# One mask product with a two-block output per PSUM bank in a causal attention kernel

## The chip, the cores and the metric

The kernel runs on all 8 cores of one Trainium2 chip. Each core computes one eighth of the rows of the output. The metric is the device time in microseconds of the slowest core.

## The reference

One decoder layer over a sequence of 1024 rows of 512 values, in float32:

```python
x = x + layernorm(attention(layernorm(x), Wq, Wk, Wv, Wo))
x = x + layernorm(ffn(layernorm(x), gate, up, down))      # silu(gate) * up, int weights with scales
# attention: 32 heads of 16, 8 key heads (4 query heads share one), RoPE
logits = einsum('bhqd,bhkd->bhqk', q, k) / sqrt(16)
logits = where(causal, logits, min)                       # the mask that this case is about
out = einsum('bhqk,bhkd->bhqd', softmax(logits), v)
```

## The kernel before

**Division of the work.** Core c takes the 128 rows c, c+8, c+16, ... as queries. Keys and values of all 1024 rows are computed on every core. The keys are cut into 8 tiles of 128 rows, the core's own queries into 8 blocks of 16 rows; block b of the queries needs key tiles 0 to b. Only in tile b the mask cuts through block b. With 4 query heads to a key head, a block has 4 x 16 = 64 columns (`QW`).

**Stages.** First come the norms, the projections, RoPE and the transposes of keys and queries (to about 43 us of the profiled execution). Then the attention phase, group by group of the 8 key heads (`g`), and last the output projection, the norms and the feed-forward part. TensorE, ScalarE, VectorE and GpSimd each follow a list of steps written out in `schedule()` (lines 84 to 223); each engine does its list strictly in order and semaphores tie them.

**The steps of the attention phase, for a group g.**
- "S" (lines 1026 to 1043): the scores with the queries as rows, in three parts, into two PSUM tiles `score` of two banks each. VectorE adds a mask and takes the row maximum in one instruction (line 795), and so frees the tile again. A score product waits until VectorE is done with the one two parts earlier (`max_ready`).
- "MP" on VectorE (lines 801, 803) splits the maximum in a high and a low part, "M" on TensorE (line 1056) transposes it, and ScalarE copies it into two rows of `qT` (line 656), so that the next scores come out with the maximum already subtracted.
- "ST" (lines 1057 to 1067): the scores once more, transposed, with the keys as rows, in float32. They take five banks, described by `ST_BANKS` (lines 54 to 60). Each entry of a bank is (key tile, first query block, column where its product begins, column of the block that the mask cuts). Banks 0 and 3 hold one key tile, banks 1, 2 and 4 hold two. After the one or two products of the keys the mask is added by a further product: the stationary operand is `late_sb[:, 0:P]` (16 rows of late keys with -1e30 or 0), the moving one `late_sb[:, P:P+QW]` (four identities of 16), both bf16. It is added to the 64 columns at `valid`, once for each key tile of the bank. The columns are 0; 0 and 448; 0 and 384; 0; 64 and 256.
- ScalarE takes the exponential of the bank into `prob` (line 664, "exp" below) and releases it. "M" and "ST" steps take the three banks `SHIFTED` (line 71) in turn; a step waits for the read of the step three turns earlier (`shifted_read`, line 1049).
- "PV" (lines 1069 to 1080) multiplies the probabilities of four groups with the values, 4 instructions of 32 columns of the array for each key tile. Those of the first four groups run between the steps of groups 3 and 4, those of the last four at the end of the phase.
- "WARM" steps multiply `no_data` and write a bank that nobody reads. Between its maxima VectorE has "LOOK" steps (line 812) over weights of the feed-forward part.

All matmuls of the kernel except the transposes are recorded at line 957, so the tile names tell them apart: those that read `late_sb` are the mask's. The order of TensorE's steps around the change, for a middle group g, is: S(g+1, 2), M(g), ST(g-1, 3), ST(g-1, 4), S(g+1, 1), ST(g, 0), ST(g, 1), S(g+2, 3), ST(g, 2); in the list for groups 3 and 4 PV steps stand behind ST(3, 2), ST(3, 4), and ST(4, 2).

Of the kernel before, what the change touches and what calls it, by code (L numbers as in the profile page):

```python
# [21 lines left out]
P = 128  # L22
# [9 lines left out]
QW = GQ * 16  # L32
# [210 lines left out]
def decoder_layer(nc, x, x_own, w_kv, w_q, wo, ffn_gu, ffn_down, gate_scale, up_scale, down_scale, mask_s, late_key,  # L243
                  ident, rope_k, rope_q, out):
    es = ExitStack()
    with es:
# [708 lines left out]
        def _(pe):  # L955
# [25 lines left out]
            for item in PE_STEPS:  # L981
                kind = item[0]
                if kind == "WARM":
                    pe.wait_ge(const_ready, 1)
                    if item[2] == TURNED[0]:
                        pe.wait_ge(xlo_ready, len(SEQ))
                    keep_clock(item[1], item[2])
                elif kind == "XT":
                    s = item[1]
                    if s == 0:  # L990
                        pe.wait_ge(ident_loaded, 16)
                    pe.wait_ge(xn_ready, s + 1)
                    if s >= 2:
                        pe.wait_ge(xlo_ready, s - 1)
                    transposed(bank[TURNED[s % 2]], lambda k: xn[:, s % 2, P * k:P * (k + 1)]).then_inc(xt_done, 1)
                elif kind == "PJ":
                    s = item[1]
                    pe.wait_ge(xhi_ready, s + 1)
                    if s == OWN_AT:
                        pe.wait_ge(wq_lo_ready, HT)  # L1000
                    elif SEQ[s] >= 2:
                        pe.wait_ge(proj_read, TILE_STEP[SEQ[s] - 2] + 1)
                    if s == 0:
                        pe.wait_ge(wkv_lo_ready, 2)
                    w_hi, w_lo = (wq_hi, wq_lo) if s == OWN_AT else (wkv_hi, wkv_lo)
                    product_of_high(proj_bank(s), lambda k: xT_hi[:, s % 2, k], lambda k: w_hi[:, k], lambda k: w_lo[:, k], range(HT))
                    pe.wait_ge(xlo_ready, s + 1)
                    product_of_low(proj_bank(s), lambda k: xT_lo[:, s % 2, k], lambda k: w_hi[:, k], range(HT)).then_inc(proj_done, 1)
                elif kind == "KT":
                    t = item[1]  # L1010
                    pe.wait_ge(klo_ready, t + 1)
                    if t == 0:
                        pe.wait_ge(const_ready, 5)
                    if t == TT - 1:
                        pe.wait_ge(xlo_ready, len(SEQ))
                    elif t:
                        pe.wait_ge(kT_ready, t)
                    transposed(keys_bank(t), lambda a: k_st[:, t % 2, 2 * a:2 * a + 2].rearrange("p g d -> p (g d)").bitcast(F32)).then_inc(kt_done, 1)
                elif kind == "QT":
                    pe.wait_ge(xlo_ready, len(SEQ))  # L1020
                    pe.wait_ge(proj_read, len(SEQ))
                    for a in range(len(QT_BANK)):
                        if a % 2 == 0:
                            pe.wait_ge(qlo_ready, a // 2 + 1)
                        transposed(bank[QT_BANK[a]], lambda h: q_st[:, 8 * a + 2 * h:8 * a + 2 * h + 2].rearrange("p h d -> p (h d)").bitcast(F32)).then_inc(qt_done, 1)
                elif kind == "S":
                    _, g, part = item
                    k = S_AT[item]
                    pe.wait_ge(kT_ready, 2 * part + 2)
                    if k >= 2:  # L1030
                        pe.wait_ge(max_ready, k - 1)

                    used = [at for at in QE_ACT + QE_DVE if at == (g // 2, g % 2) or k == QT_BANK[at[0]] // 2]
                    if set(used) & set(QE_ACT):
                        pe.wait_ge(q_act_ready, max(QE_ACT.index(at) + 1 for at in used if at in QE_ACT))
                    if set(used) & set(QE_DVE):
                        pe.wait_ge(q_dve_ready, max(QE_DVE.index(at) + 1 for at in used if at in QE_DVE))
                    pe.wait_ge(zeros_ready, 2)
                    for qb, col in SCORE_PARTS[part]:
                        for a in range(0, 2 * P * (qb + 1), BANK):  # L1040
                            z = min(a + BANK, 2 * P * (qb + 1))
                            op = mm(score[k % 2][:, col + a:col + z], qT[:, g, P * qb:P * (qb + 1)], kT[:, g // 2, a:z], True, True)
                    op.then_inc(s_done, 1)
                elif kind in ("M", "ST"):
                    g, turn = item[1], SHIFTED_AT[item]
                    o = bank[SHIFTED[turn % 3]]

                    if turn >= 3:
                        pe.wait_ge(shifted_read, turn - 2)
                    elif turn == 0:  # L1050
                        pe.wait_ge(xlo_ready, len(SEQ))
                        pe.wait_ge(proj_read, len(SEQ))
                    if kind == "M":
                        pe.wait_ge(mlo_ready, MP_AT["MP", g] + 1)
                        for qb in range(QB):
                            op = nc.tensor.transpose(o[0:2, P * qb:P * (qb + 1)], m_hl[:, g, qb].bitcast(F32), ident_sb[:])  # L1056
                    else:
                        b = item[2]
                        if b == 0:
                            pe.wait_ge(shifted_read, SHIFTED_AT["M", g] + 1)  # L1060
                        for n, (j, first, col, _) in enumerate(ST_BANKS[b]):
                            mm(o[:, col:col + QW * (HB - first)], kT[:, g // 2, P * j:P * (j + 1)], qT[:, g, QW * first:HB * QW], n == 0, False)

                        if turn == 1:
                            pe.wait_ge(late_ready, 1)
                        for n, (_, _, _, valid) in enumerate(ST_BANKS[b]):
                            op = mm(o[:, valid:valid + QW], late_sb[:, 0:P], late_sb[:, P:P + QW], False, n == len(ST_BANKS[b]) - 1)
                    op.then_inc(shifted_done, 1)
                elif kind == "PV":
                    _, u, b = item  # L1070
                    pe.wait_ge(shifted_read, SHIFTED_AT["ST", CG * u + CG - 1, b] + 1)
                    if b == 0:
                        pe.wait_ge(o_ready, u) if u else pe.wait_ge(const_ready, 7)
                    for j, _, _, valid in ST_BANKS[b]:
                        at = PROB_AT[b] + valid - ST_FIRST[b]
                        cols = slice(at, at + QW * (HB - j))
                        for c in range(CG):
                            op = mm(bank[OUT_BANK][VW * c:VW * (c + 1), QW * j:HB * QW], v_sb[:, j, CG * u + c],
                                    prob[:, c, cols], j == 0, b == SB - 1 and j == ST_BANKS[b][-1][0])
                    op.then_inc(pv_done, 1)  # L1080
                elif kind == "B":
                    u = item[1]
                    pe.wait_ge(o_ready, u + 1)
                    pe.wait_ge(max_ready, N_S)
                    transposed(bank[2 * u], lambda k: o_sb[:, u, P * k:P * (k + 1)]).then_inc(ot_done, 1)
                elif kind == "AX":
                    pe.wait_ge(atn_ready, NU)
                    transposed(bank[1], lambda k: at_n[:, k].rearrange("p u d -> p (u d)")).then_inc(ax_done, 1)
                elif kind == "WO":
                    pe.wait_ge(ahi_ready, 1)  # L1090
                    pe.wait_ge(wo_lo_ready, GQ)
                    product_of_high(bank[3], lambda h: at_hi[:, h], lambda h: wo_hi[:, h], lambda h: wo_lo[:, h], range(GQ))
                    pe.wait_ge(alo_ready, 1)
                    product_of_low(bank[3], lambda h: at_lo[:, h], lambda h: wo_hi[:, h], range(GQ)).then_inc(wo_done, 1)
                elif kind == "MOST":
                    pe.wait_ge(most_ready, 1)
                    nc.tensor.transpose(bank[0][0:1, 0:P], w_most[:], ident_sb[:]).then_inc(turned_ready, 1)
                elif kind == "LARGE":
                    pe.wait_ge(flag_ready, 1)
                    large = pe.value_load(large_w[0:1, 0:1], min_val=0, max_val=1)  # L1100
# [133 lines left out]
```

## Time and profile before

| | us |
|---|---|
| median of 3 runs | 127.78 (127.4 to 128.33) |
| the profiled execution's own time | 127.69 |
| its span, first to last instruction, slowest core (5) | 125.8 |
| spans of the eight cores | 123.7 to 125.8 |
| TensorE busy in the span | 104.1 |
| VectorE busy | 95.4 |
| ScalarE busy | 69.2 |

The span leaves out 1.9 us that lie around the first and the last instruction. Busy times count an instruction from its start to its end; TensorE's instructions overlap, so busy time is the union of them. PE is TensorE, PEld its weight loads, DVE VectorE, ACT ScalarE, POOL GpSimd.

### The profile page before, as it was taken

What the parts mean: (1) busy time and instruction counts of PE and PEld (TensorE: products, weight loads), DVE (VectorE), ACT (ScalarE), POOL (GpSimd) and SP (SyncE); (2) the same over time, 40 slices, a digit from 0 to 9 for tenths busy, and PEclk for the clock granted to TensorE, in tenths of its full rate; (3) what the DMA queues carried; (4) which work ended last, traced back from release to release, by engine and by line L of the source; (5) the groups of instructions that cost most, each with busy time, mean ns of one, the idle gap of its engine ahead of it and who ended that gap; (6) DMA issues with size and microseconds to landing.
All of it is one profiled execution on the core that took longest, in us unless ns stands there. A gap on an engine that the chain in (4) does not pass through costs nothing.

```text
span 125.8 us, 2122 instructions; the slowest of 8 cores (123.7 to 125.8 us)
## 1 busy us (share of the span) xinstructions
PE 104.1 (83%) x708; PEld 75.1 (60%) x708; DVE 95.4 (76%) x215; ACT 69.2 (55%) x137; POOL 41.7 (33%) x74
## 2 busy tenths in 40 slices
PE   5528958889888798959999998997995999999910
PEld 2117857769776435737745686644542688889800
DVE  5568499994986999999999689996597243637462
ACT  4142757665688997939854299868760122215100
POOL 7741679898569019960000000000004500000020
PEclk9997699999999999999999999999999999999996
DMA  5999999899999999995000000000000000000002
GB/s 116 218 320 269 314 296 253 230 300 334 357 318 346 346 345 326 359 365 191 23 0 0 0 0 5 0 3 0 5 0 0 5 8 0 0 0 0 0 0 83
DMA packets 3900, 18.04 MB, mean 143 GB/s; under 512 B 688, under 2 KB 1456, under 8 KB 2992
## 3 DMA queue, kind: packets, MB, share of 16 engines
q0 software_dynamic: 720, 11.01, 27.2%
q1 hardware_dynamic: 3168, 6.87, 19.1%
q8 instruction: 7, 0.11, 0.3%
q14 instruction: 5, 0.04, 0.1%
HBM read 17.62 MB, written 0.26 MB: 142 GB/s over the span
## 4 chain that ended last, share of the span: by engine, by line
PE 49%; DVE 29%; DMA 8%; issue 5%; ACT 4%; SPq 2%; DVEq 0%; POOL 0%; ACTq 0%
PE bank L957 27%; PE score L957 15%; DMA x_sb<-x 8%; DVE score L795 8%; DVE stats L721 3%; PE score L973 3%; DVE xT_lo L779 3%; SPq L473 2%; DVE xn L752 2%; DVE wq_lo L761 2%; PE bank L1056 2%; PE bank L973 2%; DVE looked_dve L812 2%; DVE k_st L775 1%; DVE m_hl L801 1%
## 5 line engine op out<-in xcount | busy, mean ns | idle before, releaser
L524 POOL TENSOR_TENSOR rstd<-var_eps,expo 128x1 f32<-128x1 f32 x12 | 7.8, 650 | 67.4 <-DVE var_eps L729 67.3
L795 DVE CUSTOM_DVE_ANT_0 score<-score,mask_sb 128x512 f32<-128x512 f32 (+3 forms) x32 | 25.7, 845 | 2.0 <-PE score L957 1.9
L664 ACT ACTIVATE prob<-bank 128x512 f32<-128x512 f32 (+2 forms) x40 | 19.8, 557 | 5.2 <-PE bank L957 4.7
L957 PE MATMUL score<-kT,qT 128*128 128x512 f32 (+1 forms) x48 | 15.3, 399 | 1.2 <-issue 0.9
L957 PE MATMUL bank<-qT,kT 128*128 128x512 f32 (+3 forms) x64 | 16.0, 339 | 0.2 <-ACT qT L656 0.2
L957 PE MATMUL bank<-no_data 128*128 128x512 bf16 x45 | 13.5, 418 | 2.7 <-issue 1.4
L957 PEld LDWEIGHTS bank<-qT,kT 128*128 128x128 f32 x64 | 10.6, 191 | 3.2 <-ACT prob L664 1.5
L973 PE MATMUL bank<-ident_sb,xn 128*128 128x128 f32 x36 | 6.3, 301 | 7.5 <-DVE xn L752 6.1
L973 PEld LDWEIGHTS bank<-ident_sb,xn 128*128 128x128 f32 x36 | 4.1, 149 | 9.9 <-DVE xn L752 8.1
L957 PEld LDWEIGHTS score<-kT,qT 128*128 128x128 f32 x48 | 7.3, 190 | 4.0 <-issue 3.7
L677 ACT ACTIVATE looked<-w_gu_first 128x1024 bf16<-128x1024 f32 x9 | 9.5, 1057 | 0.2
L957 PE MATMUL bank<-prob,v_sb 128*32 128x448 f32 (+7 forms) x128 | 9.0, 410 | 0.0
L957 PE MATMUL bank<-late_sb 128*128 128x64 bf16 x64 | 8.8, 200 | 0.0
L721 DVE BATCH_NORM_STATS2 stats<-x_sb 128x6 f32<-128x512 f32 x8 | 5.5, 687 | 4.3 <-DMA x_sb<-x 4.3
L957 PEld LDWEIGHTS bank<-no_data 128*128 128x128 bf16 x45 | 3.9, 105 | 7.9 <-issue 5.4
L618 ACT CAST xT_hi<-bank 128x512 fp32r<-128x512 f32 x9 | 5.3, 587 | 5.4 <-PE bank L973 5.2
L812 DVE CUSTOM_DVE_ANT_0 looked_dve<-w_down 128x1024 bf16<-128x1024 f32 x7 | 8.1, 1222 | 0.0
L656 ACT CAST qT<-bank 2x512 fp32r<-2x512 f32 x8 | 4.6, 575 | 5.3 <-PE bank L1056 5.2
L692 ACT ACTIVATE gate_sb<-gate_sb,rstd 128x512 f32<-128x512 f32 (+1 forms) x4 | 2.7, 670 | 7.3 <-DVE gate_sb L875 7.2
L957 PE MATMUL bank<-w_gu_first,x2T_hi 128*128 128x512 f32 x24 | 6.7, 399 | 0.0
L779 DVE TENSOR_TENSOR xT_lo<-bank,xT_hi 128x512 fp32r<-128x512 f32 x9 | 6.2, 684 | 0.5 <-ACT xT_hi L618 0.4
L957 PE MATMUL bank<-w_gu_first,x2T_lo 128*128 128x512 f32 x24 | 6.5, 390 | 0.0
(140 smaller groups left out, 244.0 us busy)
## 6 DMA issues: line engine op xcount, KB each, us to landing
w_gu_first<-ffn_gu POOLq DMA_DIRECT2D x3, 2048.0 KB, 17.0
w_down<-ffn_down POOLq DMA_DIRECT2D x1, 3584.0 KB, 21.3
x_sb<-x SPq DMA_DIRECT2D x8, 256.0 KB, 9.5
wq_raw<-w_q SPq DMA_DIRECT2D x1, 1024.0 KB, 8.8
wo_raw<-wo SPq DMA_DIRECT2D x1, 1024.0 KB, 13.9
w_gu_last<-ffn_gu POOLq DMA_DIRECT2D x1, 1024.0 KB, 12.2
gate_sc<-gate_scale SPq DMA_DIRECT2D x1, 896.0 KB, 10.1
wkv_raw<-w_kv SPq DMA_DIRECT2D x1, 512.0 KB, 4.8
```

The lines of the kernel that those rows point to most:

```text
L524: nc.gpsimd.tensor_tensor(rstd[:, slot:slot + 1], var_eps[:, slot:slot + 1], expo[:], ALU.pow).then_inc(rstd_ready, 1)
L618: nc.scalar.copy(xT_hi[:, s % 2].rearrange("p k q -> p (k q)"), bank[TURNED[s % 2]][:]).then_inc(xhi_ready, 1)
L656: nc.scalar.copy(qT[first:first + 2, g], bank[SHIFTED[turn % 3]][0:2]).then_inc(shifted_read, 1)
L664: nc.scalar.activation(prob[:, g % CG, PROB_AT[b]:PROB_AT[b + 1]], bank[SHIFTED[turn % 3]][:, ST_FIRST[b]:ST_FIRST[b] + ST_WIDTH[b]], ACT. ...
L677: nc.scalar.activation(looked[:, 0:width], look_at(LOOKS[k]).bitcast(F32), ACT.Square, accum_out=squares[:, k:k + 1]).then_inc(look_ready, 1)
L692: nc.scalar.activation(gate_sb[:, n % 2, 0:width], gate_sb[:, n % 2, 0:width], ACT.Silu, scale=rstd[:, RES:RES + 1]).then_inc(silu_ready, 1)
L721: nc.vector.bn_stats(stats[:, slot], src).then_inc(stats_ready, 1)
L779: nc.vector.tensor_tensor(xT_lo[:, s % 2].rearrange("p k q -> p (k q)"), bank[TURNED[s % 2]][:], xT_hi[:, s % 2].rearrange("p k q -> p (k ...
L795: op = nc.vector.tensor_tensor_reduce(sc, sc, mask_sb[:, S - width:S], 1.0, -3 * BIG, ALU.add, ALU.max, rowmax[:, g, qb:qb + 1])
L812: nc.vector.tensor_tensor_reduce(looked_dve[:, k % 2], piece, piece, 1.0, 0.0, ALU.mult, ALU.max, squares[:, at:at + 1]).then_inc(dve_look ...
L957: return nc.tensor.matmul(o, l, r, start=start, stop=stop)
L973: op = nc.tensor.transpose(b[:, P * k:P * (k + 1)], source(k), ident_sb[:])
```

## The change

In an "ST" step the mask of a bank with two key tiles is added by one product in place of two. Its output pattern has two blocks of 64 columns, as far apart as the two cut blocks are (448, 384 and 192 columns), and its moving operand is the same 64 columns read twice, by a step of zero. For a bank with one key tile the product stays as it was. The flag that closes the accumulation goes to the one product.

```diff
                         if turn == 1:
                             pe.wait_ge(late_ready, 1)
-                        for n, (_, _, _, valid) in enumerate(ST_BANKS[b]):
-                            op = mm(o[:, valid:valid + QW], late_sb[:, 0:P], late_sb[:, P:P + QW], False, n == len(ST_BANKS[b]) - 1)
+                        own_keys = [valid for *_, valid in ST_BANKS[b]]
+                        apart = own_keys[-1] - own_keys[0]
+                        if apart:
+                            cols = o[:, own_keys[0]:own_keys[0] + apart + QW].rearrange("p (n c) -> p n c", c=QW)[:, ::apart // QW]
+                            op = mm(cols, late_sb[:, 0:P], late_sb[:, P:P + QW].unsqueeze(1).broadcast_to([P, 2, QW]), False, True)
+                        else:
+                            op = mm(o[:, own_keys[0]:own_keys[0] + QW], late_sb[:, 0:P], late_sb[:, P:P + QW], False, True)
                     op.then_inc(shifted_done, 1)
```

## Rows read from the trace of the kernel before

**Rows 1.** The page: busy us (share of the span), instructions, and busy tenths in 40 slices
```profile
PE 104.1 (83%) x708; PEld 75.1 (60%) x708; DVE 95.4 (76%) x215; ACT 69.2 (55%) x137; POOL 41.7 (33%) x74
...
PEclk9997699999999999999999999999999999999996
```

**Rows 2.** The tile late_sb: count, duration ns min/median/max, first and last start
```profile
L957 PEld LDWEIGHTS bank<-late_sb x64: 95/96/102, 49.5 to 83.0; 128*128 128x128 bf16 x64
L957 PE MATMUL bank<-late_sb x64: 193/203/207, 49.5 to 83.1; 128*128 128x64 bf16 x64
```

**Rows 3.** Stretches of the attention phase, core 5: busy time of each engine, granted clock
```profile
core 5: us, PE busy (x) PEld busy (x) DVE busy (x) ACT busy (x) POOL busy (x), PEclk, DMA share, GB/s
49.40:55.90 6.50, 5.16 (x38) 3.87 (x37) 6.43 (x14) 4.71 (x9) 5.96 (x5) 1.00 1.00 343
55.90:60.60 4.70, 4.63 (x36) 3.68 (x36) 4.63 (x13) 3.54 (x7) 0.00 (x0) 1.00 0.58 207
60.60:73.10 12.50, 12.50 (x123) 7.67 (x120) 10.46 (x27) 6.80 (x15) 0.00 (x0) 1.00 0.00 1
73.10:78.30 5.20, 4.69 (x37) 3.74 (x37) 5.06 (x17) 5.06 (x11) 0.00 (x0) 1.00 0.01 3
78.30:87.20 8.90, 7.97 (x95) 4.58 (x95) 8.50 (x16) 6.99 (x15) 0.00 (x0) 1.00 0.00 1
sum 37.80, PE 34.96 PEld 23.54 DVE 35.08 ACT 27.10 POOL 5.96; mean PE 6.99 PEld 4.71 DVE 7.02 ACT 5.42 POOL 1.19
```

**Rows 4.** Waits between 60.6 and 73.1 us: total, times, longest
```profile
DVE score L795 <- PE score L957: 1.9, 4, 1.1
```

**Rows 5.** The chain that ended last: start us, us, what
```profile
55.97 0.60 PE bank L1056 x4
...
73.05 0.70 DVE score L795
...
78.28 0.61 PE bank L1056 x4
```

**Rows 6.** Timeline around the pair at 60.46, and four transposes of maxima
```profile
59.51 0.60 PE L1056 MATMUL bank<-ident_sb,m_hl 128*2 128x128 f32 x4
...
60.43 0.14 DVE L795 DVE_READ_ACCUMULATOR2_ANT rowmax<- 128x1 f32 x1
...
60.46 0.23 PE L957 MATMUL bank<-late_sb 128*128 128x64 bf16 x2
...
60.67 0.59 PE L957 MATMUL score<-kT,qT 128*128 128x512 f32 x2
```

**Rows 7.** Timeline around the pair at 61.69
```profile
61.68 0.12 PEld L957 LDWEIGHTS bank<-late_sb 128*128 128x128 bf16 x2
61.69 0.23 PE L957 MATMUL bank<-late_sb 128*128 128x64 bf16 x2
61.73 0.30 PEld L957 LDWEIGHTS score<-kT,qT 128*128 128x128 f32 x2
61.75 0.70 PE L957 MATMUL score<-kT,qT 128*128 128x512 f32 x2
```

**Rows 8.** Timeline around the single product at 61.33
```profile
61.33 0.20 PE L957 MATMUL bank<-late_sb 128*128 128x64 bf16 x1
61.33 0.31 PEld L957 LDWEIGHTS bank<-qT,kT 128*128 128x128 f32 x2
...
61.37 0.48 PE L957 MATMUL bank<-qT,kT 128*128 128x448 f32 x2
```

**Rows 9.** The chain: 32 products of 512 columns in a row
```profile
98.79 7.57 PE bank L957 x32
```

**Rows 10.** Timeline around the pair at 62.53, ahead of products of the shape 128*32
```profile
62.52 0.12 PEld L957 LDWEIGHTS bank<-late_sb 128*128 128x128 bf16 x2
62.53 0.23 PE L957 MATMUL bank<-late_sb 128*128 128x64 bf16 x2
...
62.69 0.16 PEld L957 LDWEIGHTS bank<-prob,v_sb 128*32 128x32 f32 x8
```

**Rows 11.** Timeline of the tail
```profile
79.52 2.34 ACT L664 ACTIVATE prob<-bank 128x320 f32<-128x320 f32 x5
...
80.83 0.42 PEld L973 LDWEIGHTS score<-ident_sb,o_sb 128*128 128x128 f32 x4
```

**Rows 12.** TensorE by form: the transposes of the maxima, mean ns of one
```profile
L1056 PE MATMUL bank<-ident_sb,m_hl 128*2 128x128 f32 x32 | 4.8, 272 | 1.7 <-DVE m_hl L803 1.7
```

**Rows 13.** The stretch with the lowest granted clock, columns as in rows 3
```profile
10.00:20.00 10.00, 7.87 (x52) 7.13 (x50) 7.94 (x20) 5.70 (x14) 5.91 (x13) 0.83 0.96 293
```

**Rows 14.** Timeline: TensorE's longest gap in the phase
```profile
54.93 0.59 PE L957 MATMUL score<-kT,qT 128*128 128x512 f32 x2 [0.91 <-issue]
```

## The prediction

> **What bounds the kernel now.** I read the page's busy shares first, then the waits of the attention phase, the chain that ended last, the same phase cut into stretches, and last the timeline around single mask products. TensorE is the busiest engine (83% of the span) with VectorE close behind at 76%, and the granted clock is at full level from the second quarter of the span on [rows 1]. The products that the change touches all run between 49.5 and 83.1 us and number 64 [rows 2]. That phase is a race of two engines. Between 49.4 and 60.6 VectorE is busy 11.06 of 11.2 us; between 60.6 and 73.1 TensorE is busy 12.50 of 12.50 and VectorE only 10.46; from 73.1 to 78.3 VectorE leads again with 5.06 of 5.2; after 78.3 neither is full, and VectorE's work there is largely the look over weights that no product of the phase waits for [rows 3]. The waits say the same: VectorE's max over the scores waits for TensorE's score products four times, 1.9 us in all, and all of it between 60.6 and 73.1 [rows 4]. The chain passes from VectorE to TensorE at 55.97, back to VectorE at 73.05, and to TensorE after 78.15 [rows 5]. So a shorter TensorE program is paid for only from about 60.6 to 73.05 and in parts of the tail up to 87 us. Before 60.6 the gain is swallowed by VectorE: the score product after the pair at 60.46 starts at 60.67 and not at once, because VectorE frees the score bank only around 60.6 [rows 6].
>
> **The change, part by part.** Of the five banks of a group, banks 1, 2 and 4 hold two key tiles, so 3 x 8 groups = 24 products go and 24 weight loads with them: 64 products become 40, of which 24 are twice as wide (128 columns). Nothing else is moved; semaphores, banks, exps and the order of the work stay. The number of columns streamed is the same.
>
> What is one of the removed ones worth? Its duration of 0.20 us [rows 2] is latency, mostly pipelined: the pair at 61.69 lasts 0.23 together, so the second starts 0.03 after the first, and the next product starts 0.06 after the first (61.69 to 61.75; 0.07 at other pairs) [rows 7]. After a single one it starts 0.04 later (61.33 to 61.37) [rows 8]. More telling are the weight loads: the float32 load that follows a single mask product begins in the same hundredth (61.33), that after a pair 0.05 later (61.68 to 61.73) [rows 7, 8]. Such a load takes 0.19 us, two of them 0.30 or 0.31, so they follow each other at 0.11 to 0.12, more than the 64 or 128 bf16 columns take. I read this as: the large product behind a mask waits for its float32 weights, and that load can't begin before the last mask product of the pair has its own. With one product in place of two the load begins 0.05 earlier, and the wider product's extra columns run beneath it. 128 columns take about 0.06: 32 products of 512 columns took 7.57 us, 0.237 each, a quarter of that 0.059 [rows 9]. So at a pair with a float32 load of the full array behind it the gain is between 0 (if the columns alone set the pace) and 0.06 (the whole distance from the pair to what follows); I take 0.04, just under the shift of the loads.
>
> The Trainium skill speaks against more than that (TensorE: Matmul & The Clock Gate, section "Wait — 56ns, not 53.3ns?"): matmuls that follow each other start N / 2.4 GHz plus about 2.5 ns apart, so by it two of 64 columns (58.3 ns) and one of 128 (55.8 ns) differ by 2.5 ns, an estimate from that page; all 24 would be 0.06 us and the sum no change. The 0.03 between the starts of a pair agrees with it [rows 7].
>
> It isn't paid everywhere. Three of the six pairs in the TensorE-bound stretch (62.53, 65.08, 69.89) have a product with probabilities behind them, which uses another shape of the array (128*32). There the next load starts not 0.05 but 0.17 after the pair's first load (62.52 to 62.69), just ahead of the modelled end of the pair at 62.76 [rows 10]: it waits for the array to drain. A merged product ends where the pair ended (0.20 plus 0.03 for 64 more columns), so I give these nothing. The others in that stretch (61.68, 68.16, 72.35) are paid. In the tail after 78.3 there are four: those at 79.23 and 80.34 have a product behind them that waits for ScalarE to free its bank (ScalarE runs five exps without a gap from 79.52 to 81.86 [rows 11]), the one at 83.03 has a product of the other shape behind it, and the one at 80.79 is followed at once by transposes (load at 80.83) and counts. The completion of a bank moves by nothing, again 0.20 + 0.03, so ScalarE gets no bank earlier except through the products that start earlier. The remaining 14 pairs lie under VectorE's full stretches and cost and bring nothing; if that cover were gone they would bring 0.04 each, 0.56 us.
>
> Sum: 4 x 0.04 = 0.16 us off the path. VectorE has 1.9 us of waits for TensorE to give back [rows 4], so nothing is late behind these. The profiled execution's own time is 127.69 us, its span 125.8 and 1.9 around it that the change doesn't touch; 127.69 - 0.16 = 127.53. The median of the runs is 0.09 above that execution, so the forecast is 127.6 us. A measurement of this kernel can tell about 1% from no change, 1.3 us; this is 0.1%.
>
> **The rivals.**
> (a) Nothing at all is gained: the columns alone set the pace, or the two-block pattern is carried out as two products after all. For it: equal columns, and 0.03 between the starts of a pair is what 64 columns need by [rows 9]. Against it: the float32 load that starts 0.05 later behind a pair. 127.8 us.
> (b) TensorE sets the pace of the whole phase, the waits on VectorE being only the visible half of a cycle in which a faster TensorE also feeds VectorE earlier. Then 24 x 0.04 = 0.96 us, 126.8; at the upper price of 0.06 it is 1.44 us, 126.3. For it: TensorE is busy 34.96 of 37.8 us in the phase. Against: VectorE has 35.08 of the same [rows 3], and has no gap before 60.6 in which it waits for a product.
> (c) Slower: the two-block output, with a source read twice by a step of zero, doesn't stream at full rate. Its place is each of the 24 products. Transposes, the nearest row with 128 columns, start 0.11 apart (four in 0.60, one 0.27) [rows 6, 12]: at that price a merged product costs 0.11 in place of 0.07 for the pair, and 10 of them in the TensorE-bound stretch and the tail give 0.4 us, 128.2. If it isn't pipelined at all and takes its 0.20, it is 0.13 each, 1.3 us on the path, 129.1 us; from there on VectorE's stretches are TensorE's as well and the price grows to 24 x 0.13 = 3.1. It decides from about 0.18 a product. For it: no product in the trace has such an output. Against it: the rate of every other product follows its columns.
> (d) The clock: 0.83 granted between 10 and 20 us means about 1.7 us of full-speed work lost there, while the attention phase runs at 1.00 throughout [rows 3, 13]. Should the less busy TensorE fall back once, that is 1.7 us, 129.5. Against it: the gap of 0.9 us before 54.93 is far longer than anything that the change opens, and the clock stayed [rows 3, 14].
>
> **How the numbers follow.** The forecast (0.05 to 0.3 us gained) has 0.74, (a) 0.12, (b) 0.07, (c) 0.05, (d) 0.02. The likeliest gives 127.6 us. Below, the range reaches (b)'s 126.8; above, the mild form of (c) at 128.2 with a tenth for the scatter of the median: 126.8 to 128.3 us. Faster by over 1% needs (b) near its upper price or a lucky median, 0.05; slower by over 1% needs (c) without pipelining or (d), 0.05; within 1% the rest, 0.90.
>
> **What would show it.** In the changed kernel's profile: 40 products from the mask's tile, 16 of 64 columns and 24 of 128, the latter at about 0.23 us. The float32 load behind a merged product starts within 0.01 of the mask's own load, as behind a single one; the large product after it ends 0.04 earlier. VectorE's waits for the score products between 60 and 73 us fall from 1.9 by about 0.1, and the start of the transposes of the last maxima (78.28) moves forward by 0.1 or so, the last chain piece of TensorE by 0.04 more. It is wrong if the waits of VectorE on TensorE don't change though the loads move, if a merged product lasts well over 0.23 or delays what follows by over 0.11, if the phase shrinks by more than 0.5 us, or if a granted clock under 1.00 appears between 50 and 87 us.

## The result and the profile after

The changed kernel takes 132.85 us (median of 10 runs) beside 127.79 us for the kernel before in the same comparison: the ratio is 1.043, with an interval of 1.039 to 1.047. The forecast was 127.6 us and a range of 126.8 to 128.3. The change makes the kernel 4.3% slower, and not by anything that it does in the attention phase.

There it does nearly what was forecast. The mask's tile, answering to [rows 2], core 5:

```profile
L957 PEld LDWEIGHTS bank<-late_sb x40: 95/96/99, 48.8 to 81.7; 128*128 128x128 bf16 x40
L957 PE MATMUL bank<-late_sb x40: 203/230/233, 48.8 to 81.8; 128*128 128x128 bf16 x24, 128*128 128x64 bf16 x16
```

40 products, 24 of them with 128 columns and 0.23 us long. The timeline around the product that replaced the pair at 61.69 [rows 7]:

```profile
60.49 0.10 PEld L957 LDWEIGHTS bank<-late_sb 128*128 128x128 bf16 x1
60.50 0.23 PE L957 MATMUL bank<-late_sb 128*128 128x128 bf16 x1
60.50 0.31 PEld L957 LDWEIGHTS score<-kT,qT 128*128 128x128 f32 x2
60.54 0.71 PE L957 MATMUL score<-kT,qT 128*128 128x512 f32 x2
```

The float32 load behind it starts in the next hundredth (60.49 to 60.50), where it started 0.05 later behind a pair. The waits between 59.4 and 71.9 us, the same stretch of the work as in [rows 4], fell by a tenth:

```profile
DVE score L795 <- PE score L957: 1.8, 4, 1.1
```

The chain has the phase's beginning and end. From the transposes of the third group's maxima to the copy of the last output there are 85.27 - 54.78 = 30.49 us; before, 86.55 - 55.97 = 30.58 ([rows 5], and the copy in the next fence but one). So the phase gained 0.09 us. The loss lies behind it. The chain of core 5 in the changed kernel, start and length in us:

```profile
54.78 0.60 PE bank L1056 x4
...
85.27 0.59 ACT o_sb L668
...
93.28 1.08 PE bank L957 x5
94.36 4.66 issue
99.02 1.03 PE bank L957 x2
100.05 0.85 PE score L973 x4
100.90 9.92 PE bank L957 x35
```

And the same places in the kernel before, core 5:

```profile
86.55 0.60 ACT o_sb L668
...
94.61 1.08 PE bank L957 x5
95.69 1.39 issue
97.08 0.60 PE bank L957 x2
97.68 0.44 PE score L973 x4
```

"issue" is time in which TensorE waited for nothing that the profile shows. Here it stands between the last clock-keeping products ahead of the flag and the first two behind it. In the program there is only one thing between them: TensorE waits for the flag for large weights, loads it, compares it, and jumps over the code for large weights (`with pe.If(large > 0): feed_forward(True)`, else `feed_forward(False)`, lines 1172 to 1175 of the kernel before). That took 1.39 us, and now 4.66. On the eight cores it was 1.38 to 1.62 us before and is 4.23 to 5.18 after. VectorE isn't late with the flag: it has written it when the piece begins, in both kernels, on core 2 of the changed kernel at 94.38 + 0.13 = 94.51 us, with the piece from 94.55:

```profile
94.38 0.13 DVE L850 TENSOR_SCALAR large_w<-most 1x1 int32<-1x1 f32 x1
```

The rest of the loss is the clock. Core 5, the slowest of this profile, lies on the half of the chip that was granted less clock in this execution than the other (0.907 on core 5), so core 2 is read instead. Its busy times by stretch in the changed kernel (the columns are those of [rows 3], the granted clock is the number behind POOL's):

```profile
89.00:94.00 5.00, 4.80 (x22) 2.90 (x23) 4.46 (x11) 3.17 (x6) 0.78 (x2) 1.00 0.00 0
94.00:99.00 5.00, 0.55 (x3) 0.05 (x1) 1.93 (x6) 0.00 (x0) 2.33 (x3) 0.92 0.02 3
99.00:104.00 5.00, 4.79 (x14) 3.20 (x15) 0.69 (x1) 0.59 (x1) 0.00 (x0) 0.50 0.02 3
104.00:109.00 5.00, 5.00 (x22) 4.08 (x21) 1.44 (x2) 0.72 (x1) 0.00 (x0) 0.90 0.01 2
```

And in the kernel before, core 2:

```profile
94.00:99.00 5.00, 3.58 (x18) 1.98 (x17) 2.79 (x7) 0.59 (x1) 2.52 (x3) 1.00 0.01 3
99.00:104.00 5.00, 5.00 (x24) 4.13 (x23) 1.84 (x3) 0.72 (x1) 0.00 (x0) 1.00 0.02 5
```

TensorE did almost nothing from 94 to 99 us, and from 99 to 104 the granted clock was 0.50, the lower of its two levels (1.2 GHz); before it never left 1.00 there. On core 2 the sum is: the gap 4.67 - 1.39 = 3.28 us; from its end to the first split of the new activations (`x2T_lo`, line 843) 2.55 us in place of 1.69, so 0.86 at the lower clock; and from there to the end of the feed-forward part 22.79 in place of 21.17, so 1.62. Together 5.76 us, less the 0.1 us gained. The spans of core 2 differ by 5.5 us (130.4 and 124.9); the medians, each of the slowest core, by 5.06.

That the clock follows the gap can be read within one execution: in kernel a2 below four cores have the long gap and four the short one. Between 95 and 105 us the granted clock of the four with the short gap is 1.00, that of the other four 0.67 to 0.84 in the first 5 us and 0.52 to 0.88 in the next 5.

### The profile page after: what moved, and what is told of

Same layout as the page of the kernel before. It is cut to its first block, busy times and chain, and to the rows that moved or that the text cites. A ratio compares the mean times of both kernels' runs of the same rounds, so it can differ in the third digit from the quotient of the medians.

```text
span 132.3 us, 2074 instructions; the slowest of 8 cores (128.2 to 132.3 us)
## 1 busy us (share of the span) xinstructions
PE 109.6 (83%) x684; PEld 79.5 (60%) x684; DVE 95.1 (72%) x215; ACT 69.3 (52%) x137; POOL 40.8 (31%) x74
## 4 chain that ended last, share of the span: by engine, by line
PE 54%; DVE 27%; issue 8%; ACT 4%; DMA 4%; SPq 1%; DVEq 0%; POOL 0%; ACTq 0%
PE bank L957 28%; PE score L957 17%; DVE score L795 8%; DMA x_sb<-x 4%; PE bank L973 3%; PE score L973 3%; DVE stats L721 3%; DVE xn L752 3%; PE bank L1056 2%; DVE m_hl L801 2%; DVE xT_lo L779 1%; DVE wq_lo L761 1%; DVE k_st L775 1%; DVE wkv_lo L757 1%; ACT k_st L643 1%
## 5 line engine op out<-in xcount | busy, mean ns | idle before, releaser
L957 PE MATMUL bank<-no_data 128*128 128x512 bf16 x45 | 15.1, 459 | 6.0 <-issue 4.7
L957 PE MATMUL bank<-late_sb 128*128 128x128 bf16 (+1 forms) x40 | 8.8, 219 | 0.0
L957 PE MATMUL bank<-w_gu_first,x2T_hi 128*128 128x512 f32 x24 | 8.0, 464 | 0.0
L957 PE MATMUL bank<-w_gu_first,x2T_lo 128*128 128x512 f32 x24 | 7.3, 433 | 0.0
```

Source lines behind the costliest of these rows:

```text
L957: return nc.tensor.matmul(o, l, r, start=start, stop=stop)
```

## The experiments

**The cause: what is executed, or where the code lies.** The change takes 24 products and 24 weight loads, 48 instructions, out of TensorE's stream ahead of the branch, and so moves the branch and its target. The first four kernels tell that from the two-block product itself. Where small products are added, here and below, each is

```python
mm(bank[b][:, 0:QW], no_data[:, 0:P], no_data[:, 0:QW], True, True)
```

*a1*: the changed kernel with 24 such products at the start.

```diff
                     keep_clock(item[1], item[2])
+                    if item[1] == 9:
+                        small(24, item[2])
```

> The changed kernel, with 24 small products of 64 columns (48 instructions with their weight loads) added on TensorE at the start, in its idle time before the first transposes. Theory P (place of the branch in the instruction stream): the changed kernel has 48 instructions fewer ahead of TensorE's branch to the feed-forward part, and so the code it jumps to isn't at hand; the added 48 put the branch back where it was: the gap of 4.66 us at the branch is 1.4 us again and the time is 127 to 128.5 us. Rival B (the two-block output itself slows TensorE or leaves it in a state that slows what follows): nothing changes, about 132.9 us.

*a2*: the kernel before without the second product; it leaves out the mask of the second cut block, so its output is wrong, but TensorE has as many instructions as in the changed kernel.

```diff
-                        for n, (_, _, _, valid) in enumerate(ST_BANKS[b]):
-                            op = mm(o[:, valid:valid + QW], late_sb[:, 0:P], late_sb[:, P:P + QW], False, n == len(ST_BANKS[b]) - 1)
+                        valid = ST_BANKS[b][0][3]
+                        op = mm(o[:, valid:valid + QW], late_sb[:, 0:P], late_sb[:, P:P + QW], False, True)
```

> The kernel before, with the mask's second product left out in the banks with two key tiles (the second cut block isn't masked): as many instructions as the changed kernel, but no two-block output. Theory P: as slow as the changed kernel, 131.5 to 134 us, with a gap of over 4 us at the branch. Rival B: as fast as the kernel before, 127 to 128.5 us.

*a3*: the kernel before with more code in the branch that isn't taken.

```diff
             with pe.If(large > 0):
                 feed_forward(True)
+                for _ in range(320):
+                    pe.wait_ge(const_ready, 1)
```

> The kernel before, with 160 more instructions (320 waits, two to an instruction) at the end of the branch that isn't taken (the one for large weights), so that nothing more is executed but the target of the jump lies 160 instructions farther. Theory P: the target is out of reach of what is at hand: a gap of over 4 us at the branch and 131 to 134 us. Rival B, and any cause that lies in executed work: no difference, 127 to 128.5 us.

*a4*: the changed kernel with the branches exchanged.

```diff
-            with pe.If(large > 0):
-                feed_forward(True)
-            with pe.Else():
-                feed_forward(False)
+            with pe.If(large < 1):
+                feed_forward(False)
+            with pe.Else():
+                feed_forward(True)
```

> The changed kernel with TensorE's two branches exchanged: the one for small weights, which is taken here, stands first and directly behind the comparison, so that nothing is jumped over. Theory P: the gap at the branch shrinks from 4.66 us to well under 1.4 us, 125.5 to 127.3 us, faster than the kernel before. Rival B: 132 to 133 us, or at most the 1.4 us of the kernel before given back.

Measured (four runs each), beside 127.61 us of the kernel before on the same chip: a1 127.58 us (ratio 1.0005, 0.995 to 1.006), a2 132.53 (1.040, 1.033 to 1.047), a3 132.80 (1.041, 1.035 to 1.047), a4 128.26 (1.005, 0.998 to 1.013). The tile's row of a1 still has all 24 wide products:

```profile
L957 PE MATMUL bank<-late_sb x40: 202/229/233, 49.9 to 82.5; 128*128 128x128 bf16 x24, 128*128 128x64 bf16 x16
```

The chain of a1 at the branch, core 1:

```profile
95.13 1.39 issue
96.52 0.61 PE bank L957 x2
```

The chain of a3, core 5:

```profile
95.76 4.72 issue
100.47 1.03 PE bank L957 x2
101.51 0.85 PE score L973 x4
102.36 9.54 PE bank L957 x35
```

With the two-block products kept and 48 instructions put back the whole loss is gone; without any two-block product but with 48 instructions fewer it is there; and a3 loses as much though it executes what the kernel before executes. So the cause is where the target of the jump lies in the code, and not the new product. The Trainium skill has such a rule (Runtime: NRT & Kernel Launch, section "Instruction fetch mechanics"): code is prefetched in sequence, and a taken branch to a target outside what is loaded waits until a DMA has brought it. The trace agrees, and it shows the DMA: queue 8, of the kind "instruction", moves 7 packets of together 0.11 MB in the kernel before, 0.016 MB each, and they follow TensorE's stream of instructions (the first starts at 29 to 32 us in the kernel before and at 10 to 11 us in g2 below, which has 232 instructions more at TensorE's start). The queue on core 2 from 84 to 94 us (40 slices of 0.25 us; the packet starts at 88.73), the kernel before:

```profile
GB/s 0 0 0 0 0 0 0 0 0 0 0 0 0 0 0 0 0 0 66 0 0 0 0 0 0 0 0 0 0 0 0 0 0 0 0 0 0 0 0 0
q8 instruction: 1, 0.02, 0.6%
```

The changed kernel, 84 to 94 us, and then 94 to 99 us (slices of 0.125 us; the packet starts at 96.46):

```profile
DMA packets 0, 0.00 MB, mean 0 GB/s; under 512 B 0, under 2 KB 0, under 8 KB 0
```

```profile
GB/s 0 0 0 0 0 0 0 0 0 0 0 0 0 0 0 0 0 0 0 131 0 0 0 0 0 0 0 0 0 0 0 0 0 0 0 0 0 0 0 0
q8 instruction: 1, 0.02, 1.7%
```

In the kernel before a block of code is loaded 6 us ahead of the flag. In the changed kernel it isn't. There a packet starts 1.95 us behind the writing of the flag and takes 1.33 us (1.7% of 16 engines over 5 us), and TensorE's first product follows 1.43 us behind its end. This holds for all the runs: on each of the 75 cores with a stall right behind the jump (changed kernel, a2, a3, b3, d1, d2, e1, g1, h1 but for one core, h2) a packet of this queue starts 1.8 to 2.5 us behind the flag, and TensorE goes on 1.4 to 2.0 us behind its end.

a4 lowered the gap to 1.02 or 1.03 us on all cores, as expected, but not the time to the 125.5 to 127.3 us that I had given. In the kernel before most of the gap is covered: VectorE works on the input of the transposes until 97.14 (0.48 us from 96.66), and they start at 97.52, so some 0.3 us were to be had.

In a2 the cores differ. Its chains, core 1 and then core 0, and their queue from 84 to 94 us in the same order:

```profile
94.39 1.39 issue
95.78 0.61 PE bank L957 x2
```

```profile
94.40 5.16 issue
99.55 0.63 PE bank L957
```

```profile
q8 instruction: 1, 0.02, 0.8%
...
DMA packets 0, 0.00 MB, mean 0 GB/s; under 512 B 0, under 2 KB 0, under 8 KB 0
```

Four of its cores had 1.38 or 1.39 us and four 4.21 to 5.16, with nothing between. Exactly the four with the short gap had loaded a block 4.7 or 4.8 us ahead of the flag; the other four had loaded none since 78 to 80 us. By their spans, the other runs of the changed kernel have such cores too (up to four, with 123.7 to 126.2 us). The time is that of the slowest core, so one that stalls is enough.

**Where the edges are.** The next kernels move the branch and its target together (small products at the start, as in a1) or the target alone (code in the branch that isn't taken). *b1*, *b2*: the changed kernel with `small(4, ...)` and `small(12, ...)`. *b3*: as a3 with 192 waits, which the program holds in 96 instructions. *b5*: the changed kernel with the untaken branch cut.

```diff
-                for kind, n in FFN:
+                for kind, n in (FFN[:4] if low else FFN):
```

> The changed kernel with 4 small products (8 instructions) added at the start of TensorE's work. Theory P, refined: the code is loaded in blocks, and what counts is whether the target lies in a block that is already there, so there is an edge somewhere between 0 and 48 instructions added (both ends are measured). Below the edge the gap at the branch is over 4 us on at least some cores, above it 1.4 to 1.6 us on all eight. A rival, P2 (the gap grows with the distance in small steps, or each added instruction helps a bit): gaps between the two, about 4 us. I expect this one below the edge. By the Trainium skill (Runtime: NRT & Kernel Launch, section Instruction fetch mechanics), which has blocks of 256 instructions and two of them at hand, an estimate with the instructions that the program has ahead of the branch puts the edge below 37.

> The changed kernel with 12 small products (24 instructions) added. Theory P: either as the changed kernel (over 4 us) or as the kernel before (1.4 to 1.6 us on all cores), nothing between on any core; with b1 it narrows the edge. I lean to the short gap. P2: about 3 us.

> The kernel before with 96 instructions more in the branch that isn't taken. With 160 more the gap was over 4 us on all cores. Theory P: no core has a gap between 1.6 and 4 us; 96 more still fit, 1.4 to 1.6 us on all eight. P2: a gap near 3 us. By the page of the Trainium skill named for b1, the edge for this kernel lies between 104 and 141 more, so that 96 fit (an estimate).

> The changed kernel, nothing moved ahead of the branch, but with the branch that isn't taken cut from 360 to 188 instructions (its steps after the third pair of gate and up products are left out; they aren't executed here). Theory P: the target lies near enough: gaps of 1.4 to 1.6 us on all cores and 127 to 128.5 us. Rivals in which the place of the branch alone counts, or something in the executed work of the changed kernel: gaps over 4 us and about 132.5 us.

*d1*, *d2*: the kernel before with `small(48, ...)` and `small(64, ...)` behind `feed_forward(True)`. *f1*: the same with `small(32, ...)`. *g1*: the kernel before with `small(60, ...)` at the start; *g2* with `small(123, ...)` there and 2 in place of 9 clock-keeping products.

> The kernel before with 48 small products (96 instructions with their weight loads) more in the branch that isn't taken. b3 lengthened it by 96 instructions of two waits each, and every core had a gap over 4 us; if the chip's program holds one wait to an instruction, those were 192. Theory P with that reading: 96 real instructions still fit, 1.4 to 1.6 us on all cores. If instead the edge lies below 96: over 4 us on all cores. By the page of the Trainium skill named for b1, with the edge that b1 showed, the estimate is that 104 to 112 instructions more are the edge.

> The same with 64 small products (128 instructions). Theory P: over 4 us on all eight cores, since 160 more were too many and the page's estimate of the edge is 104 to 112. A short gap would put the edge between 128 and 160 and the estimate would be wrong.

> The kernel before with 32 small products (64 instructions) more in the branch that isn't taken; 96 more were too many. Theory P: there is an edge of distance between 0 and 96 with nothing between the two gaps; I expect this one below it, 1.4 to 1.6 us. By the page of the Trainium skill named for b1 the edge can lie under 96 only if the branch that isn't taken has some 10 to 15 more instructions in the chip's program than I count (360); then 64 still fit.

> The kernel before with 60 small products (120 instructions) more at the start, so branch and target move together. Theory P with blocks: moved on this far, the target crosses into the next block but one and the long gap of over 4 us is back, though the kernel only got longer ahead of the branch. Rival (only fewer instructions ahead of the branch are bad, more never are): 1.4 to 1.6 us.

> The kernel before with 232 instructions more at the start (123 small products, 7 of the 9 clock-keeping ones left out). Theory P with blocks: moved on by nearly one block the short gap is back, 1.4 to 1.6 us on all cores, if g1 showed the long one. Rival (a reach that isn't in blocks, or a program that is simply too long): over 4 us. The start may take 1 us longer, so the gap decides here, not the time. By the page of the Trainium skill named for b1 (blocks of 256 instructions), the short gap returns between about 210 and 216 more, an estimate.

All but the first two rows and a3 stand for a single run, beside 127.61 to 127.82 us of the kernel before; the gaps are the "issue" pieces at the branch in the chains of the eight cores. Instructions ahead of the branch are counted against the kernel before; distance is that from the branch to its target, as I count it from the program (two for each product).

| kernel | ahead | distance | gaps on the eight cores, us | us |
|---|---|---|---|---|
| before | 0 | 360 | 1.38 to 1.62 | 127.79 |
| changed | -48 | 360 | 4.23 to 5.18 | 132.85 |
| b1 | -40 | 360 | 1.28 to 1.61 | 127.33 |
| b2 | -24 | 360 | 1.38 to 1.62 | 127.35 |
| b5 | -48 | 188 | 1.29 to 1.52 | 127.35 |
| f1 | 0 | 424 | 1.38 to 1.62, and then 2.22 to 2.75 | 132.38 |
| b3 | 0 | 456 | 4.27 to 4.86 | 133.25 |
| a3 | 0 | 520 | 4.40 to 5.00 | 132.8 |
| d1 | 0 | 456 | 4.36 to 5.18 | 134.91 |
| d2 | 0 | 488 | 4.28 to 5.14 | 132.9 |
| g1 | +120 | 360 | 4.41 to 4.73 | 132.58 |
| g2 | +232 | 360 | 1.39 to 1.61 | 127.61 |

What follows: 8 instructions (4 small products that do nothing) at the start are worth 5 us. The gap has two values and doesn't grow with the distance, which leaves no room for the theory of small steps. b5 removes the loss while everything ahead of the branch stays, so the place of the branch alone isn't it either; place and distance count together. The queue says how. Ahead of the flag all cores of the kernel before, a1, b1, b2, g2, a3, b3, d1, d2 and f1 load one more block, 5.3 to 7.5 us early; those of the changed kernel, b5, e1 and g1 load none in these 8 us. So the place of the branch decides whether one more block is there, and the distance whether the target lies in what is there: with it 360 is near enough and 456 isn't, without it 188 is and 360 isn't. And it is not that a shorter program is worse: 40 fewer and 24 fewer are fine, 120 more are bad, 232 more are fine again. That is what code held in blocks looks like, and packets of one size fit it.

f1 shows the end of a block. Its chain on core 0:

```profile
94.25 1.60 issue
95.85 0.38 PE bank L957
96.23 0.11 PE score L973
96.34 2.44 issue
98.78 0.90 PE score L973 x3
```

The jump itself is short, but behind the first of four transposes, which wait for nothing more in the program, TensorE stands for another 2.44 us: it has run into the next block, and that isn't there. The packet for it starts at 96.23 us, 2.0 us behind the flag, ends at 97.19, and the transpose follows 1.6 us later (1.3 to 1.6 on the eight cores). The kernel before has a packet at the same place (2.0 to 2.1 us behind the flag), but there TensorE needs its code only later, and it costs nothing. The queue of f1, 96 to 99 us in slices of 0.075 us:

```profile
GB/s 0 0 0 218 0 0 0 0 0 0 0 0 0 0 0 0 0 0 0 0 0 0 0 0 0 0 0 0 0 0 0 0 0 0 0 0 0 0 0 0
```

So with 64 instructions added a border lies some 7 instructions behind the target (two clock-keeping products, one transpose and a wait), and in the kernel before some 71 behind it. With 96 added the target is beyond it, which is why b3 and d1 have the long gap.

My expectations of b3 and d1 missed: I had 96 more fitting. They rested on an estimate from the page of the Trainium skill that they name, with blocks of 256 instructions and two at hand. By that the short gap should hold over 512 - 360 = 152 places of the branch; from the edge at -44 (between b1 and the changed kernel) to the border at +71 that f1 shows there are about 115. The measurement decides: the blocks are there, the window isn't what I worked out. Whether it is smaller or my count of 360 from the program is some 37 too low, these runs don't tell. A period of 256 fits g1 and g2, but isn't shown by them.

**Why some cores escape.** In a2, with the branch at -48, half the cores had the short gap. *e1*: the changed kernel with 5 in place of 9 clock-keeping products at the start (-56). *h1* and *h2*: e1 and g1 with two more looks on VectorE (two reductions of 1.22 us over weights) ahead of the flag; h1 and h2 have a single run each.

```diff
                     dve.wait_ge(dve_look_ready, len(DVE_LOOKS))
+                    for extra in range(2):
+                        piece = look_at(DVE_LOOKS[-1]).bitcast(F32)
+                        nc.vector.tensor_tensor_reduce(looked_dve[:, extra], piece, piece, 1.0, 0.0, ALU.mult, ALU.max,
+                                                       squares[:, len(LOOKS) + len(DVE_LOOKS) - 1:]).then_inc(dve_look_ready, 1)
+                        dve.wait_ge(dve_look_ready, len(DVE_LOOKS) + extra + 1)
```

> The changed kernel with 4 of the 9 clock-keeping products at the start left out, 8 instructions fewer again ahead of the branch (56 fewer than before). In the changed kernel and in a2 (48 fewer) some cores had the short gap in some executions; adding 8 instructions gave the short gap on all. Theory P-edge: at 48 fewer the branch stands in the last few instructions of its block, and whether the next block but one is already being loaded is a close race; 8 instructions away from that border no core has the short gap in any execution: all spans over 128 us. Rival (the race has another cause, such as the other cores' traffic): some cores at 124 to 126 us, as in a2.

> The kernel of e1 (56 instructions fewer ahead of the branch than before, long gap on all eight cores of its trace) with two more looks on VectorE ahead of the flag, so that the branch is decided some 2.4 us later while TensorE's instruction stream stays the same. Theory T: the block with the target begins to load when TensorE enters the block of the branch, and in e1 it isn't there yet when the branch comes; given 2.4 us more the gap behind the flag is 1.4 to 1.6 us on all or nearly all cores, and the kernel isn't slower than e1 though it does more (129 to 131 us). Rival (place alone decides): over 4 us on all cores, about 135 us.

> The kernel of g1 (120 instructions more ahead of the branch, long gap on all eight cores) with the same two looks more. Theory T: here the target lies a block farther, which isn't loaded before the branch however long it waits: over 4 us on all cores, about 135 us. If this one gets the short gap too, then time alone decides and blocks don't matter.

e1: 132.75 us (1.038, 1.032 to 1.044); 4.30 to 5.01 us on all eight cores of its trace. Of the 32 spans of its four runs 27 are over 128 us, three lie between 127.5 and 128, and two are 125.9 and 126.4. So "over 128 us on all" missed; the last two may be cores that escaped (those of a2's trace had 124.2 to 126.9 us), which spans alone don't tell. Fewer escape than in a2, at the least. h1: seven of eight cores kept a gap of 3.38 to 4.71 us in spite of 2.4 us more time, and one had 1.89, a value between the two levels. Its chain, core 5, the writing of the flag there, and its queue from 94 to 99 us (slices of 0.125 us; the packet starts at 96.91):

```profile
96.25 1.45 PE bank L962 x5
97.71 1.89 issue
99.59 1.03 PE bank L962 x2
```

```profile
97.16 0.13 DVE L850 TENSOR_SCALAR large_w<-most 1x1 int32<-1x1 f32 x1
```

```profile
GB/s 0 0 0 0 0 0 0 0 0 0 0 0 0 0 0 0 0 0 0 0 0 0 0 131 0 0 0 0 0 0 0 0 0 0 0 0 0 0 0 0
```

h2: 3.22 to 5.03 us on all eight. These numbers look like a shorter stall, and aren't one. On ten of these fifteen cores the five clock-keeping products ahead of the jump end up to 1.1 us behind the flag and so cover a part of it. Counted from the writing of the flag to the first product behind the jump, the seven cores of h1 need 4.48 to 5.04 us and those of h2 4.32 to 5.14, as e1 does (4.34 to 5.05) and g1 (4.44 to 4.77). On none of the fifteen did the queue load anything in the 8 us ahead of the flag. So my theory that the target's block is on its way and only needs time fails on seven cores of eight: nothing was on its way. On the eighth, core 5, the packet starts 0.38 us ahead of the flag and TensorE goes on 2.31 us behind the flag: it had only the rest of the loading left. That the place alone decides fails on this core. h1 took 137.73 us and h2 135.25, beside 129.09 us of the kernel before. So neither is faster for the wait. How a core escapes is shown, by a load ahead of the flag; why some cores start one and others with the same program don't stays open.

**Is there a version that beats both?** *c1* is a4 in more runs (12 of each), *c2* the kernel before with the same exchange.

> The changed kernel with the taken branch first (the same kernel as a4, in more rounds). Theory P: the gap is 1.0 us on all cores, and 0.3 us less than in the kernel before lie between the flag and the first transposes behind it; with 0.16 us from the merged products the ratio to the kernel before is 0.994 to 1.000. The rival, that the two-block products cost something that a1 hid in its scatter: above 1.003.

> The kernel before with the taken branch first: against c1 it shows what the merged products bring by themselves once the branch doesn't matter. Theory P: 0.1 to 0.3 us slower than c1, 0.995 to 1.001 of the kernel before; the difference to c1 is likely inside the scatter. If the two-block products were slow, it would be faster than c1 by over 0.5 us.

Beside 127.72 us before: c1 127.73 us (1.0002, 0.9974 to 1.0030), c2 127.69 us (0.9979, 0.9951 to 1.0007). The gap is 1.02 or 1.03 us on all cores of c1, 1.02 to 1.12 in c2. I had expected 0.994 to 1.000 for c1 and c2 slower than it by 0.1 to 0.3 us; c1 came out just above that, and c2 0.04 us faster than c1. With the branch made harmless in both, merged and separate products can't be told apart, and neither can be told from the kernel before. The exchange isn't faster, but it takes the place of the code out of the time: no jump is taken. Nothing measured here beats the kernel before by more than the scatter.

## Why the prediction was wrong

- *Which engine sets the pace in the phase, and that most pairs are hidden*: right as far as it can be read. VectorE's waits fell by 0.1, and the transposes of the last maxima start 77.03 - 54.78 = 22.25 us behind those of the third group, before 78.28 - 55.97 = 22.31.
- *The weight load moves forward by 0.05, and 0.04 of it is gained at four pairs, 0.16 us*: the load moved as forecast, the size was off. The phase gained 0.09 us, about 0.02 at each of the four; from the mask's product at 60.50 to the third product behind it at 61.09 there are 0.59 us, before 61.69 to 62.29, 0.60.
- *The two-block product streams at full rate*, against rival (c): right; it lasts 0.23 us and delays nothing, and a1 keeps all 24 at no loss.
- *"Nothing else is moved"*: this is the step that failed; the sum had no term for it, and it cost 3.28 us at the jump and 2.48 us of clock behind it (core 2). I counted semaphores, banks, exps and the order of the work, and not the instructions themselves as things with an address. 48 fewer of them move everything behind, among it a branch with its target 360 instructions on. The block with the target was then no longer loaded ahead, TensorE stood until a DMA had brought it, and the piece at the jump went from 1.39 to 4.67 us. The gap of 1.39 us behind the flag stands in the chain of the kernel before as "issue", and I never asked what it was: the longest such piece behind the attention phase, at TensorE's only comparison.
- *The range*: it was built from the costs of what is executed and reached to 128.3 us. (d), the clock, had 1.7 us for a fall (measured: 0.86 + 1.62 = 2.48 on core 2), but for a fall in the attention phase by a less busy TensorE. It fell behind a gap of 4.67 us, which came first and was no part of it. No rival had a stall in the fetching of code.
- *What would show it wrong*: I named a shrinking phase, slower products and a clock under 1.00 between 50 and 87 us. None came; the loss began at 94 us.

## What to carry to other kernels

Where an engine's program has a jump over a long branch, any edit that changes the number of its instructions can cost or save microseconds far from the edit. So look in the chain for "issue" right behind a flag, see whether a packet of the instruction queue lies in that piece, and measure the edit with the branch made harmless (taken code first, or a few idle instructions ahead) before the edit itself is judged. Put the code that is normally taken directly behind the comparison. A gap of over 4 us on TensorE was paid twice here, the second time through the clock that it was granted afterwards; one of 1.4 us was not.

## What the runs showed of the hardware that was not expected

- From the writing of the flag to the first product behind the jump there are 1.3 to 1.7 us or 4.2 to 5.2 us, with nothing between but one core of h1 (2.31); the 8 instructions between b1 and the changed kernel decide between them on all cores of the two traces.
- The loading of code is visible: packets of 0.016 MB on queue 8, 0.9 to 1.7 us each. TensorE goes on 1.3 to 2.0 us behind the end of the one that it waits for (all stalls of these runs).
- Code that is never executed can cost time by its length (a3: 1.041).
- Without a taken jump 1.02 us are left between the last product ahead of the flag and the first behind it (c1).
- The eight cores run the same instructions and can land on different sides of the edge in one execution (a2: four and four).
- After a gap of 4.67 us the granted clock was 0.50 over the next 5 us and 0.90 over the 5 behind them (core 2).
